# Experts stage of a two-layer transformer kernel: VectorE's update of X moves into the chunk's own units, the gate and the mix move two units later, and two PSUM tenants change banks

## The chip, the cores and the metric

The kernel runs on one core of one Trainium2 chip. The metric is the device time in microseconds of one execution. Five engines run side by side and meet only at semaphores: TensorE (PE), VectorE (DVE), ScalarE (ACT), GpSimd (POOL) and SyncE (SP), which here issues the DMAs.

## The reference, cut to what matters

The input is 4096 tokens of 128 channels. Six stages follow each other: a gated feed-forward, a time-mixing block, the feed-forward again, the experts block, a causal flow attention, and the experts block again. Only the experts block is touched. It runs twice, as stage 4 and as stage 6:

```
xn = layernorm(x) * gamma + beta                     # x is itself a layernorm of the running X
abel_out = gelu(xn @ abel_w + abel_b)
topw, topi = top_k(xn @ moe_gate_w + moe_gate_b, 2)  # softmax over the two
h  = gelu(einsum(xn, ew1) + eb1)                     # 8 experts, 256 hidden each
eo = einsum(h, ew2) + eb2
moe_out = sum over experts of eo * weight
for i in range(3): moe_out = moe_out @ expm(gens[i])
gate  = sigmoid(concat(abel_out, moe_out) @ gc_w + gc_b)
mixed = abel_out * (1 - gate) + moe_out * gate
X = X + 0.5 * (layernorm(X) + mixed)
```

## The kernel before, in words

All of X stays in SBUF, as 32 tiles of 128 tokens. A stage works through eight chunks of 512 tokens. One step of the experts stage holds three chunks at once: it works on chunk i (`mid`), prepares chunk i+1 (`lead`) and finishes chunk i-1 (`lag`). So a stage has a step with `lead` alone, a first step with `lead` and `mid` (called step 0 below), six full steps (a loop of three passes with two steps each), a step without `lead` (step 7), and a step with `lag` alone.

A step has 16 units u, one for each half of an expert's hidden layer. Each engine runs its own instruction list in order, written out by hand unit by unit. The stream of unit u passes through four engines:

- PE: three fp16 matmuls of 128x512, the first product, here mm1(u), into one of the PSUM banks 0 to 4.
- ACT: gelu(u) (L1005), in place in PSUM.
- DVE: hw(u) (L1329), the gelu times the expert's weight, PSUM to SBUF.
- ACT: high(u) (L997), the fp16 part of hw(u). It stands one unit later in ACT's list, so ACT's order is gelu(u), high(u-1).
- POOL: low(u) (L794), what the fp16 part left over. Both inputs and the output lie in SBUF.
- PE: the second product of unit u-6, three more fp16 matmuls, into bank 5.

Around this stream stand the pieces that the change touches:

- Routing of chunk i+1. PE turns its normalised tile (L1571, `turn_chunk`) in unit 1, ACT copies it (L1000, L1001), DVE takes the low part (L1339), PE makes the logits (L1684) in unit 3. DVE finds the two best experts in unit 4 (L1361 to L1371), compares with an iota in unit 6 (L1374 twice, L1376, L1377: four small dependent operations with both inputs in SBUF, called the compare block below) and forms the weights in unit 7 (L1381, L1383). PE turns the weights in unit 10 (L1696), DVE copies them (L1394), and SP spreads them by DMA through DRAM.
- Gate and mix of chunk i-1. DVE forms `dm` in unit 3 (L1322) and `gs` in unit 5 (L1335, two SBUF inputs). PE sums over channels in unit 8 (L1677), ACT takes the tanh in unit 9 (L1017). DVE forms the mix `m` and then `r` in unit 10 (L1353, L1356), PE turns `r` in unit 12 (L1691), and DVE adds it to X in unit 13 (L1215), in stage 4 with the statistics of the next norm (L1178).
- X times `keep` plus `shift` (L1347): four operations for each chunk, on DVE in units 8, 11, 12 and 14, for chunk i+1.
- PE makes the `abel` product (three matmuls) in unit 12, behind the turn of `r`. ACT reads it in unit 13.
- ACT normalises chunk i+2 in units 10, 11, 12 and 15 (L911).

Bank 6 holds the turned tile, then the gate, then the mix and the turned `r`. Bank 7 holds the logits, then the turned weights, then the `abel` product.

Of the kernel before, what the change touches and what calls it, by code (L numbers as in the profile page):

```python
# [5 lines left out]
ALU = mybir.AluOpType  # L6
# [9 lines left out]
P = 128  # L16
# [126 lines left out]
def macaron_kernel(nc, ins, out):  # L143
# [12 lines left out]
    with ctx:  # L156
# [693 lines left out]
        def _(act):  # L850
# [141 lines left out]
            def experts(S, first, number):  # L992
                def step(i, p, lead, mid, lag, onward):
# [4 lines left out]
                    def copies(i):  # L998
                        act.wait_ge(S.tr, i + 2)
                        A(mo.xn, bank[6][:, :], ACT.Copy).then_inc(S.xn, 1)  # L1000
                        A(mo.xhi[:, 1 - p, :], bank[6][:, :], ACT.Copy).then_inc(S.xhi, 1)  # L1001
                    for u in range(NU):
# [10 lines left out]
                        if onward and u in (10, 11, 12, 15):  # L1013
                            normalise(i + 2, p, S.z, first, number, [(10, 11, 12, 15).index(u)])
                        if lag and u == 9:
                            act.wait_ge(S.gate, i)
                            A(bank[6][:, :], bank[6][:, :], ACT.Tanh, scale=0.5, bias=gcbh[:, :]).then_inc(S.tg, 1)  # L1017
# [74 lines left out]
        def _(dve):  # L1092
# [213 lines left out]
            def experts(S, first, number):  # L1306
# [3 lines left out]

                ZADD = (8, 11, 12, 14)

                def step(i, p, lead, mid, lag):
# [3 lines left out]
                    for u in range(NU):  # L1317
# [13 lines left out]

                        if lag and u == 5:
                            dve.wait_ge(S.dm, i)
                            dve.wait_ge(S.g0, i)
                            STT(out=mo.gs, in0=mo.dm, scalar=gcw[:, 1:2], in1=mo.g0[:, n, :], op0=ALU.mult,  # L1335
                                op1=ALU.add).then_inc(S.gs, 1)
                        if lead and u == 3:
                            dve.wait_ge(S.xhi, i + 2)
                            TT(mo.xlo[:, n, :], bank[6][:, :], mo.xhi[:, n, :], ALU.subtract).then_inc(S.xlo, 1)  # L1339
                        if lead and u in ZADD:  # L1340
                            if u == ZADD[0]:
                                dve.wait_ge(S.z, i + 2)
                                if isinstance(i, int) and i < first + 1:
                                    dve.wait_ge(LN.rstd, 4 * number - (3 if i + 1 == first else 0))
                            k = tile_of(i + 1 - first, ZADD.index(u), number)
                            tile, c = X[:, bass.ds(k * P, P)], bass.ds(k, 1)
                            last = TS(tile, tile, keep[:, c], shift[:, c], ALU.mult, ALU.add)  # L1347
                            if u == ZADD[-1]:
                                last.then_inc(S.zadd, 1)
                        if lag and u == 10:  # L1350

                            dve.wait_ge(S.tg, i)
                            STT(out=bank[6][:, :], in0=bank[6][:, :], scalar=1.0, in1=mo.dm, op0=ALU.add,  # L1353
                                op1=ALU.mult).then_inc(S.m, 1)
                            dve.wait_ge(S.m, i)
                            STT(out=mo.r, in0=bank[6][:, :], scalar=0.5, in1=mo.ab[:, n, :], op0=ALU.mult,  # L1356
                                op1=ALU.add).then_inc(S.r, 1)
                        if lead and u == 4:
                            own.at(i + 1)
                            dve.wait_ge(S.logits, i + 2)  # L1360
                            own.link(TT(mo.lgs, bank[7][:, 0:TILES * E].rearrange("p (t e) -> p t e", e=E),  # L1361
                                        gate_b4[:, :, :], ALU.add), wait_apart)
# [8 lines left out]
                            own.link(dve.tensor_copy(mo.topf, mo.topi))  # L1371
                        if lead and u == 6:
                            for m in range(2):
# [3 lines left out]
                            own.link(TT(mo.diff, mo.eq[:, 0, :, :], mo.eq[:, 1, :, :], ALU.subtract))  # L1377
                        if lead and u == 7:
                            dve.wait_ge(S.th, i + 2)
# [3 lines left out]
                            TT(mo.wd, mo.wd, mo.sum, ALU.add).then_inc(S.wpair, 1)  # L1383
                        if lag and u == 13:
                            dve.wait_ge(S.rT, i)
# [97 lines left out]
        def _(pe):  # L1483
# [158 lines left out]
            def experts(S, first, number):  # L1642
# [3 lines left out]
                def step(i, p, lead, mid, lag):  # L1646
# [11 lines left out]
                    for u in range(NU):  # L1658
# [10 lines left out]
                        if lead and u == 1:  # L1669
                            after(pe, S.x, i)  # L1670
                            turn_chunk(Z, n, S.z, i + 2, S.tr, 6)
                        if lag and u == 8:

                            pe.wait_ge(S.gs, i)
                            if lead:
                                pe.wait_ge(S.xlo, i + 2)
                            mm(bank[6][:, :], ones128[:, :], mo.gs, start=True, stop=True).then_inc(S.gate, 1)  # L1677
                        if lead and u == 3:
                            pe.wait_ge(S.xn, i + 2)
                            if mid:  # L1680
                                pe.wait_ge(S.wT, i + 1)
                            after(pe, S.abel, i)
                            for t in range(TILES):
                                last = mm(bank[7][:, t * E:(t + 1) * E], mo.xn[:, t * P:(t + 1) * P], gate_g[:, :],  # L1684
                                          start=True, stop=True)
                            last.then_inc(S.logits, 1)
                        if lag and u == 12:
                            pe.wait_ge(S.r, i)
# [163 lines left out]
```

## Time and profile before

| | us |
|---|---|
| median of 3 runs | 1015.31 |
| lowest and highest of them | 1014.34 and 1016.78 |
| time of the profiled execution | 1016.21 |
| its span, first to last instruction | 1014.5 |
| PE busy in the span | 849.1 |
| DVE, ACT, POOL busy | 721.6, 647.5, 605.8 |
| first experts stage, about | 314 to 544 |
| second experts stage, about | 783 to 1012 |

The profile is of one execution. A row of the timeline gives the start, the duration, the engine, the source line, what is written and read, and in square brackets the idle time of the engine before it with what ended it. A matmul row lasts longer than the distance to the next one, because matmuls overlap; distances between starts are what counts.

### The profile page before, as it was taken

How to read it: one execution, taken by the hardware profiler on the slowest of the kernel's cores; microseconds unless marked ns; L12 is line 12 of the kernel's file. 1: busy time of each engine (PE TensorE's matmuls, PEld its weight loads, DVE VectorE, ACT ScalarE, POOL GpSimd, SP SyncE). 2: the span in 40 equal slices, each digit the busy share in tenths (PEclk: the TensorE clock that was granted, in tenths of full speed). 3: DMA queues.
4: the chain of work that ended last, by engine and by line, in shares of the span. 5: the costliest groups of instructions: out<-in, count | busy, mean ns of one | idle time of the engine just before them, and what ended most of it. 6: DMA issues, size and time to landing. Idle time of an engine off the chain costs nothing.

```text
span 1014.5 us, 14076 instructions
## 1 busy us (share of the span) xinstructions
PE 849.1 (84%) x3821; PEld 452.7 (45%) x3830; DVE 721.6 (71%) x1549; ACT 647.5 (64%) x1169; POOL 605.8 (60%) x611
## 2 busy tenths in 40 slices
PE   7879677677965999999995688888886899999997
PEld 6734233364432444444443355555543344444442
DVE  6945479955564877888863277777776788878884
ACT  3177499958745888788783443333322787878874
POOL 2164776557458766666675254444457766666674
PEclk9999799959997999999997799999997999999998
DMA  8000000000002222211120000000000312232220
GB/s 211 11 2 0 0 0 1 1 1 1 0 0 84 84 85 84 83 61 55 56 80 0 1 0 1 1 1 1 1 1 1 122 56 85 93 94 94 94 94 22
DMA packets 27407, 42.10 MB, mean 42 GB/s; under 512 B 5321, under 2 KB 19037, under 8 KB 27357
## 3 DMA queue, kind: packets, MB, share of 16 engines
q1 hardware_dynamic: 27356, 41.52, 12.6%
q8 instruction: 21, 0.34, 0.1%
q14 instruction: 30, 0.24, 0.1%
HBM read 39.15 MB, written 2.36 MB: 41 GB/s over the span
## 4 chain that ended last, share of the span: by engine, by line
PE 32%; issue 22%; DVE 20%; POOL 14%; ACT 10%; SPq 1%; DVEq 0%; POOLq 0%; ACTq 0%; DMA 0%
PE bank L1488 7%; PE bank L1490 6%; PE bank L1489 6%; POOL arena L814 5%; POOL arena L758 4%; DVE arena L1329 3%; PE bank L1714 3%; ACT bank L1005 3%; DVE arena L1376 1%; POOL rstd L716 1%; DVE arena L1374 1%; PE bank L1691 1%; ACT arena L997 1%; DVE arena L1335 1%; PE bank L1684 1%
## 5 line engine op out<-in xcount | busy, mean ns | idle before, releaser
L794 POOL TENSOR_TENSOR arena<-arena 128x512 f16<-128x512 f32 x256 | 296.4, 1170 | 127.5 <-ACT arena L997 125.5
L1329 DVE TENSOR_TENSOR arena<-bank,arena 128x512 f32<-128x512 f32 x256 | 173.3, 685 | 75.0 <-ACT bank L1005 58.6
L997 ACT ACTIVATE arena<-arena 128x512 f16<-128x512 f32 x256 | 160.9, 628 | 71.8 <-DVE arena L1329 70.9
L1005 ACT ACTIVATE bank<-bank,eb 128x512 f32<-128x512 f32 x256 | 166.6, 655 | 15.5 <-PE bank L1490 15.3
L821 POOL TENSOR_TENSOR arena<-arena 128x512 f32<-128x512 f32 (+1 forms) x24 | 32.7, 1372 | 117.7 <-DVE arena L1452 90.0
L1488 PE MATMUL bank<-arena,ew1hi 128*128 128x512 f16 x256 | 98.5, 385 | 1.8 <-DVE arena L1329 1.8
L1489 PE MATMUL bank<-arena,ew1hi 128*128 128x512 f16 x256 | 98.4, 384 | 0.0
L1488 PE MATMUL bank<-arena,ew2hi 128*128 128x512 f16 x256 | 97.3, 380 | 0.8 <-POOL arena L794 0.6
L1490 PE MATMUL bank<-arena,ew1lo 128*128 128x512 f16 x256 | 97.9, 382 | 0.0
L1489 PE MATMUL bank<-arena,ew2hi 128*128 128x512 f16 x256 | 97.3, 380 | 0.0
L1490 PE MATMUL bank<-arena,ew2lo 128*128 128x512 f16 x256 | 97.3, 380 | 0.0
L758 POOL TENSOR_TENSOR arena<-arena 128x512 f16<-128x512 f32 x48 | 54.9, 1158 | 54.8 <-ACT arena L925 54.8
L1721 PE MATMUL bank<-arena,until 128*128 128x512 f32 x128 | 62.9, 615 | 14.2 <-DVE arena L1408 13.1
L1488 PE MATMUL bank<-arena,f0hi 128*128 128x512 f16 x144 | 55.3, 384 | 19.4 <-POOL arena L758 13.5
L814 POOL TENSOR_TENSOR arena<-arena 128x1024 f32<-128x1024 f32 x32 | 61.7, 1951 | 0.0
L1419 DVE SCALAR_TENSOR_TENSOR arena<-arena,bank 128x1024 f32<-128x1024 f32 x16 | 19.5, 1221 | 55.2 <-PE bank L1714 55.2
L1239 DVE SCALAR_TENSOR_TENSOR arena<-bank,arena 128x512 f32<-128x512 f32 x48 | 33.0, 690 | 32.9 <-ACT arena L932 28.2
L911 ACT ACTIVATE Z<-X,nbias,rstd 128x128 f32<-128x128 f32 (+1 forms) x128 | 52.5, 487 | 5.4 <-POOL pool_spare L729 5.4
L1490 PE MATMUL bank<-arena,f0lo 128*128 128x512 f16 x144 | 55.3, 384 | 0.0
L1489 PE MATMUL bank<-arena,f0hi 128*128 128x512 f16 x144 | 55.3, 384 | 0.0
L1571 PE MATMUL bank<-ident,Z 128*128 128x128 f32 x192 | 31.2, 288 | 28.4 <-ACT Z L911 16.0
L1408 DVE TENSOR_TENSOR arena<-bank,arena 128x512 f32<-128x512 f32 x64 | 42.5, 686 | 11.1 <-PE bank L1721 11.1
(273 smaller groups left out, 1873.9 us busy)
## 6 DMA issues: line engine op xcount, KB each, us to landing
arena<-wrows SPq DMA_DIRECT2D x64, 512.0 KB, 5.6
X<-in_L_attn_x_dram SPq DMA_DIRECT2D x8, 256.0 KB, 4.5
out_dram<-X SPq DMA_DIRECT2D x8, 256.0 KB, 6.8
arena<-in_L_ffn_ew_dram SPq DMA_DIRECT2D x2, 512.0 KB, 6.7
arena<-in_L_ffn_ew_dram SPq DMA_DIRECT2D x1, 1024.0 KB
wrows<-arena SPq DMA_DIRECT2D x16, 16.0 KB
arena<-in_L_ffn_gens_dram SPq DMA_DIRECT2D x1, 192.0 KB, 2.5
arena<-in_L_ffn_w_gate_dram SPq DMA_DIRECT2D x1, 192.0 KB, 3.0
```

The source lines that it names most:

```text
L758: pool.tensor_tensor(f0.hlo[:, u, :], f0.h[:, u % 2, :], f0.hhi[:, u, :], ALU.subtract).then_inc(S.hlo, 1)
L794: pool.tensor_tensor(mo.hlo[:, u % 8, :], mo.hw[:, u % 4, :], mo.hhi[:, u % 8, :], ALU.subtract).then_inc(S.hlo, 1)
L814: pool.tensor_tensor(fl.kv[:, b, :].rearrange("p (h m d) -> p h m d", d=HD, m=HD), key.to_broadcast([P, HEADS, HD, HD]), value.to_broadcas ...
L911: last = A(Z[:, zp, t * P:(t + 1) * P], X[:, bass.ds(tile * P, P)], ACT.Identity, bias=bias[:, bass.ds(tile, 1)], scale=scale[:, bass.ds(t ...
L997: A(mo.hhi[:, u % 8, :], mo.hw[:, u % 4, :], ACT.Copy).then_inc(S.hhi, 1)
L1005: A(bank[MM1_BANK[u]][:, :], bank[MM1_BANK[u]][:, :], ACT.Gelu, scale=1.0 / WS, bias=eb1[:, u:u + 1]).then_inc(S.gelu, 1)
L1329: TT(mo.hw[:, u % 4, :], bank[MM1_BANK[u]][:, :], mo.wB[:, p, u // EB, :], ALU.mult)\
L1408: TT(fl.prod[:, b % 2, h * CH:(h + 1) * CH].rearrange("p (h m d) -> p h m d", d=HD, m=HD), bank[5 + h].rearrange("p (h m d) -> p h m d", d ...
L1488: mm(dst, whi, xhi, start=start, stop=False, skip_group_check=True)
L1489: mm(dst, whi, xlo, start=False, stop=False, skip_group_check=True)
L1490: return mm(dst, wlo, xhi, start=False, stop=stop, skip_group_check=True)
L1721: mm(bank[5 + h], until[:, :], fl.kv[:, b, h * CH:(h + 1) * CH], start=True, stop=True)\
```

## The change

- On DVE the four X updates move to units 0, 1, 2 and 9 and belong to the chunk in work: they are done in steps with `mid`, not in steps with `lead`. The wait for the norm's scale factors moves with them.
- `gs` moves from unit 5 to unit 6, the gate's matmul from unit 8 to 10, its tanh from 9 to 11, `m` from 10 to 12, `r` from 10 to 13, the turn of `r` from 12 to 14, the addition to X from 13 to 15.
- The compare block moves from unit 6 to 7, the weights from unit 7 to 8. Their turn on PE stays in unit 10.
- The turned tile goes to bank 7 and the logits to bank 6. The waits that guard the banks move with them.

```diff
@@ ScalarE
-                        A(mo.xn, bank[6][:, :], ACT.Copy).then_inc(S.xn, 1)
-                        A(mo.xhi[:, 1 - p, :], bank[6][:, :], ACT.Copy).then_inc(S.xhi, 1)
+                        A(mo.xn, bank[7][:, :], ACT.Copy).then_inc(S.xn, 1)
+                        A(mo.xhi[:, 1 - p, :], bank[7][:, :], ACT.Copy).then_inc(S.xhi, 1)
-                        if lag and u == 9:
+                        if lag and u == 11:
                             act.wait_ge(S.gate, i)
                             A(bank[6][:, :], bank[6][:, :], ACT.Tanh, scale=0.5, bias=gcbh[:, :]).then_inc(S.tg, 1)
@@ VectorE
-                ZADD = (8, 11, 12, 14)
+                ZADD = (0, 1, 2, 9)
-                        if lag and u == 5:
+                        if lag and u == 6:
                             dve.wait_ge(S.dm, i)
                             dve.wait_ge(S.g0, i)
                             STT(out=mo.gs, in0=mo.dm, scalar=gcw[:, 1:2], in1=mo.g0[:, n, :], op0=ALU.mult,
                                 op1=ALU.add).then_inc(S.gs, 1)
-                            TT(mo.xlo[:, n, :], bank[6][:, :], mo.xhi[:, n, :], ALU.subtract).then_inc(S.xlo, 1)
-                        if lead and u in ZADD:
+                            TT(mo.xlo[:, n, :], bank[7][:, :], mo.xhi[:, n, :], ALU.subtract).then_inc(S.xlo, 1)
+                        if mid and u in ZADD:
+                            if isinstance(i, int) and i == first and u in (ZADD[0], ZADD[-1]):
+                                dve.wait_ge(LN.rstd, 4 * (number - 1) + 1 if u == 0 else 4 * number)
                             if u == ZADD[0]:
-                                dve.wait_ge(S.z, i + 2)
-                                if isinstance(i, int) and i < first + 1:
-                                    dve.wait_ge(LN.rstd, 4 * number - (3 if i + 1 == first else 0))
-                            k = tile_of(i + 1 - first, ZADD.index(u), number)
+                                dve.wait_ge(S.z, i + 1)
+                            k = tile_of(i - first, ZADD.index(u), number)
-                        if lag and u == 10:
+                        if lag and u == 12:
 
                             dve.wait_ge(S.tg, i)
                             STT(out=bank[6][:, :], in0=bank[6][:, :], scalar=1.0, in1=mo.dm, op0=ALU.add,
                                 op1=ALU.mult).then_inc(S.m, 1)
+                        if lag and u == 13:
                             dve.wait_ge(S.m, i)
                             STT(out=mo.r, in0=bank[6][:, :], scalar=0.5, in1=mo.ab[:, n, :], op0=ALU.mult,
                                 op1=ALU.add).then_inc(S.r, 1)
-                            own.link(TT(mo.lgs, bank[7][:, 0:TILES * E].rearrange("p (t e) -> p t e", e=E),
+                            own.link(TT(mo.lgs, bank[6][:, 0:TILES * E].rearrange("p (t e) -> p t e", e=E),
-                        if lead and u == 6:
+                        if lead and u == 7:
                             for m in range(2):
                                 own.link(TT(mo.eq[:, m, :, :], iota8[:, :, :],
                                             mo.topf[:, :, m:m + 1].to_broadcast([P, TILES, E]), ALU.is_equal))
                             own.link(TT(mo.sum, mo.eq[:, 0, :, :], mo.eq[:, 1, :, :], ALU.add))
                             own.link(TT(mo.diff, mo.eq[:, 0, :, :], mo.eq[:, 1, :, :], ALU.subtract))
-                        if lead and u == 7:
+                        if lead and u == 8:
                             dve.wait_ge(S.th, i + 2)
-                        if lag and u == 13:
+                        if lag and u == NU - 1:
                             dve.wait_ge(S.rT, i)
                             dve.wait_ge(S.zadd, i)
@@ TensorE
                         if lead and u == 1:
-                            after(pe, S.x, i)
-                            turn_chunk(Z, n, S.z, i + 2, S.tr, 6)
-                        if lag and u == 8:
+                            after(pe, S.abel, i)
+                            if mid:
+                                pe.wait_ge(S.wT, i + 1)
+                            turn_chunk(Z, n, S.z, i + 2, S.tr, 7)
+                        if lag and u == 10:
 
                             pe.wait_ge(S.gs, i)
                             if lead:
-                                pe.wait_ge(S.xlo, i + 2)
+                                pe.wait_ge(S.dtop, i + 2)
                             mm(bank[6][:, :], ones128[:, :], mo.gs, start=True, stop=True).then_inc(S.gate, 1)
                         if lead and u == 3:
                             pe.wait_ge(S.xn, i + 2)
-                            if mid:
-                                pe.wait_ge(S.wT, i + 1)
-                            after(pe, S.abel, i)
+                            after(pe, S.x, i)
                             for t in range(TILES):
-                                last = mm(bank[7][:, t * E:(t + 1) * E], mo.xn[:, t * P:(t + 1) * P], gate_g[:, :],
+                                last = mm(bank[6][:, t * E:(t + 1) * E], mo.xn[:, t * P:(t + 1) * P], gate_g[:, :],
                                           start=True, stop=True)
-                        if lag and u == 12:
+                        if lag and u == 14:
                             pe.wait_ge(S.r, i)
```

## Rows read from the trace of the kernel before

**Rows 1.** Windows: us of one step; PE, PEld, DVE, ACT, POOL busy; PEclk; DMA.
```profile
386.43:414.02 27.59, 25.79 (x124) 12.33 (x123) 22.20 (x54) 22.43 (x43) 18.62 (x17) 1.00 0.21 77
```

**Rows 2.** Waits of PE over five full steps, 358.84 to 496.63.
```profile
PE bank L1691 <- DVE arena L1356: 7.1, 5, 1.4
```

**Rows 3.** The chain that ended last, in one full step: start, us, what.
```profile
407.27 0.67 ACT bank L1005
...
415.47 0.70 DVE arena L1329
...
416.20 0.04 ACT arena L997
...
420.41 0.70 DVE arena L1356
...
421.16 0.66 PE bank L1691 x4
```

**Rows 4.** Timeline of DVE in the same full step.
```profile
405.81 0.69 DVE L1322 SCALAR_TENSOR_TENSOR arena<-bank,arena 128x512 f32<-128x512 f32 x1 [1.11 <-PE bank L1490]
...
407.96 0.69 DVE L1329 TENSOR_TENSOR arena<-bank,arena 128x512 f32<-128x512 f32 x1 [0.26 <-ACT bank L1005]
...
411.65 0.74 DVE L1335 SCALAR_TENSOR_TENSOR arena<-arena,gcw 128x512 f32<-128x512 f32 x1
412.31 0.68 DVE L1329 TENSOR_TENSOR arena<-bank,arena 128x512 f32<-128x512 f32 x1
412.92 1.07 DVE L1374 TENSOR_TENSOR arena<-iota,arena 128x32 f32<-128x32 f32 x2
414.02 1.03 DVE L1376 TENSOR_TENSOR arena<-arena 128x32 f32<-128x32 f32 x1
415.09 0.19 DVE L1377 TENSOR_TENSOR arena<-arena 128x32 f32<-128x32 f32 x1
```

**Rows 5.** Timeline of ACT in the same full step.
```profile
412.48 0.64 ACT L1005 ACTIVATE bank<-bank,eb 128x512 f32<-128x512 f32 x1
...
413.64 0.64 ACT L1005 ACTIVATE bank<-bank,eb 128x512 f32<-128x512 f32 x1
...
418.96 0.63 ACT L997 ACTIVATE arena<-arena 128x512 f16<-128x512 f32 x1
419.48 0.49 ACT L911 ACTIVATE Z<-X,nbias,rr 128x128 f32 x1
419.87 0.66 ACT L1005 ACTIVATE bank<-bank,eb 128x512 f32<-128x512 f32 x1
420.44 0.63 ACT L997 ACTIVATE arena<-arena 128x512 f16<-128x512 f32 x1
```

**Rows 6.** Timeline of PE: in step 0, then in the same full step.
```profile
335.14 0.60 PE L1696 MATMUL bank<-ident,arena 128*8 128x128 f32 x4
...
416.54 0.60 PE L1696 MATMUL bank<-ident,arena 128*8 128x128 f32 x4 [0.38 <-DVE arena L1383]
...
421.75 0.39 PE L1488 MATMUL bank<-arena,abhi 128*128 128x512 f16 x1
...
422.40 0.38 PE L1488 MATMUL bank<-arena,ew1hi 128*128 128x512 f16 x1
```

**Rows 7.** Timeline of POOL: in step 0, the full step, and step 7.
```profile
331.44 2.35 POOL L794 TENSOR_TENSOR arena<-arena 128x512 f16<-128x512 f32 x2 [0.39 <-ACT arena L997]
...
412.56 2.45 POOL L794 TENSOR_TENSOR arena<-arena 128x512 f16<-128x512 f32 x2 [1.74 <-ACT arena L997]
...
517.61 3.84 POOL L794 TENSOR_TENSOR arena<-arena 128x512 f16<-128x512 f32 x3 [0.24 <-ACT arena L997]
```

**Rows 8.** Timeline of DVE: in step 0, and in step 7.
```profile
332.72 1.11 DVE L1377 TENSOR_TENSOR arena<-arena 128x32 f32<-128x32 f32 x1
...
518.72 1.71 DVE L1335 SCALAR_TENSOR_TENSOR arena<-arena,gcw 128x512 f32<-128x512 f32 x1
```

**Rows 9.** The line L1347: duration in ns, least, median, most.
```profile
L1347 DVE TENSOR_SCALAR X<-X,keep,shift x64: 325/706/1262, 313.5 to 975.8; - x48, 128x128 f32<-128x128 f32 x16
```

## The prediction

> **What bounds the kernel now.** I read four views: the page, the windows of one step, PE's waits, then the chain that ended last with the timelines beside it. On the page PE is busy for 849.1 of 1014.5 us (the table above), so what a reordering can win is PE's idle time. The change touches 12 full steps, six in each experts stage, and a few steps at their edges. A full step lasts 27.59 us, PE is busy in 25.79 of it at a granted clock of 1.00 [rows 1]. The 1.80 us left are mainly two stalls of PE: 1.4 us each time for the turn of `r`, which waits for DVE, five times in five steps [rows 2], and 0.38 us for the turn of the weights [rows 6]. The ceiling of any gain is thus 12 x 1.80 = 21.6 us.
>
> Why is `r` late? The chain [rows 3] starts at gelu(4), 407.27, runs through DVE (best two, hw(5), `gs`, hw(6), the compare block), reaches hw(7) at 415.47, passes to ACT as high(7) at 416.20, then tanh and gelu(10), and returns to DVE for hw(10), `m`, and `r` at 420.41; PE turns it at 421.16. From there PE runs without a gap to the next gelu(4) at 407.27 + 27.59 = 434.86. The loop is 13.89 us of DVE and ACT plus 13.70 us of PE. What lengthens or shortens it changes each full step by as much.
>
> **The change part by part.** I walk the new lists through the same step, from the same gelu(4) at 407.27.
>
> *PE's half.* Both products of units 13 and 14, and `abel`, which stood behind the turn of `r`, now stand ahead of it. These are five triples of 0.65 us (421.75 to 422.40 is one, [rows 6]): the half from the turn to the next gelu(4) becomes 13.70 - 3.25 = 10.45 us. The gate's matmul moves from unit 8 to 10, in front of a turn for which PE waits anyway: nothing.
>
> *DVE's part.* Up to 411.65 nothing changes. There `gs` stands now, 0.66 long, and then hw(6), 0.61 long [rows 4]. The two change places: hw(6) at 411.65, `gs` at 412.26. hw(7) needs gelu(7), which ACT starts at 412.48 [rows 5]; gelu to hw is 0.69 (407.27 to 407.96, [rows 3, 4]), so it stands at 413.17, where before it came at 415.47. The compare block starts at 413.78. Today it takes from 412.92 to hw(7) at 415.47, 2.55 us [rows 3, 4]. Call this time B. hw(8) then starts at 413.78 + B, and the turn of the weights comes at hw(8) + 1.07 (now 415.47 to 416.54, [rows 3, 6]).
>
> *ACT's part.* high(8) follows hw(8) by 0.73 (as 416.20 follows 415.47). Then ACT must do high(8), gelu(10), high(9), normalise, gelu(11), high(10), normalise, tanh, gelu(12), high(11), normalise, and start gelu(13), because hw(13) stands ahead of `r` in DVE's list. From start to start a high takes 0.52, a normalise 0.39, a gelu 0.57 [rows 5], and I take the tanh as a gelu: 4 x 0.52 + 3 x 0.39 + 4 x 0.57 = 5.53. Then 0.69 to hw(13), 0.61 for it, and 0.75 from `r` to its turn (420.41 to 421.16). From hw(8) to the turn of `r` it is 0.73 + 5.53 + 0.69 + 0.61 + 0.75 = 8.31 us.
>
> *The new loop* is 10.45 + (413.78 - 407.27) + B + 8.31 = 25.27 + B, equal to today's 27.59 at B = 2.32. PE today reaches the turn of `r` at 421.16 - 1.42 = 419.74, 3.20 behind the turn of the weights; with the five triples it would reach it at hw(8) + 1.07 + 3.20 + 3.25 = hw(8) + 7.52. So about 0.8 us of stall stay there, and the turn of the weights, which PE reaches at 416.54 - 0.38 = 416.16, finds one too. The stall is not removed, it is split.
>
> *What is B?* The block is four dependent operations. Free, one takes 0.19 [rows 4]; four with their gaps and the way to hw give B = 1.1, the lower bound. Beside POOL's low() they last until POOL's instruction ends: today the first L1374 until low(5) ends, L1376 1.03 us until low(6) ends at 412.56 + 2.45 = 415.01, and L1377 0.19 because POOL has no work then [rows 4, 7]. In step 0, with POOL at work from 331.44 to 333.79, L1377 too lasts 1.11 us [rows 7, 8]. In the new order POOL does have a third piece: high(7) follows gelu(8) at 413.64 + 0.57 = 414.21, lasts 0.63 [rows 5], and low(7) is ready at about 414.95, before low(6) ends. low(5), low(6) and low(7) run back to back, and each may hold an operation of the block. If low(5) starts at 412.56 as today, low(7) ends at about 416.2 and hw(8) comes at 416.6, B = 2.8. If `gs`, now at 412.26, delays low(5) to about 412.95, hw(8) comes at 416.95, B = 3.2. That `gs` can cost POOL time is seen in step 7: three low() with it among them take 3.84 us, where two take 2.35, and `gs` itself 1.71 [rows 7, 8]. If each of the four operations met a low() of its own, B would be about 3.4, the upper bound. I take B = 3.0, between the two cases of three low(). The loop is then 28.27, +0.68 us per full step, 12 x 0.68 = +8.2 us.
>
> The Trainium skill (SBUF — State Buffer, Who interferes with whom) says that a VectorE instruction with two SBUF inputs and a GpSimd instruction that reads SBUF exclude each other for the whole instruction, the one that starts first winning. The trace agrees (1.03 us where 0.19 is the free duration). By that rule `gs`, first at 412.26, blocks low(5), and the sum would go by B = 3.2: 12 x 0.88 = 10.6 us in place of 8.2.
>
> *X updates.* One takes 0.33 us free and up to 1.26 us held [rows 9]. DVE's idle time in the units ahead of `dm` ends with 1.11 us right before it, and hw(4) has 0.26 us more to spare [rows 4]. I put the first update at no cost, and of the other two one held, 1.2 us, which pushes `dm` by about 0.1: nothing reaches hw(4). With that cover gone, it would be up to 1.2 us a step. The update in unit 9 delays hw(10), which ACT wants about 1 us later: nothing. Units 8, 11, 12 and 14 lose theirs, but DVE waits for ACT there: nothing gained.
>
> *Banks and unit 15.* The turned tile now waits for the copy of the weights and for `abel` of the step before, both done more than a unit earlier. The logits wait for X's addition in unit 15, two PE units ahead or more. The addition and its statistics, now behind hw(15), share DVE's idle time ahead of `dm`. All three: nothing.
>
> *Edges.* In step 0 the turn of the weights finds no wait now (335.14, [rows 6]). With hw(7) ahead of the block (0.61) and one more held operation (1.11 - 0.19) it comes up to 1.5 us later; I estimate that later small waits absorb half of it, +0.8 per stage. The X updates of step 0 meet POOL's norm chain, estimate +0.5 in all. In step 7 no block exists, and the turn of `r` (421.16 to 421.75, 0.59) leaves the way of mm1(13): -0.5 per stage. The DMAs' issue follows the weights, up to a unit later, and they have most of a step to land: nothing. Sum: 1.6 + 0.5 - 1.0 = +1.1 us.
>
> **Sum.** 8.2 + 1.1 = +9.3 us. Against the profiled execution, 1016.2 us (span 1014.5 plus 1.7 around it), that makes 1025.5. That execution is 0.9 above the median of the runs, so on the median's scale it is 1015.3 + 9.3 = 1024.6 us.
>
> **The rivals.**
> *Faster: the block slips ahead of low(7).* low(7) is ready at 414.95 and low(6) ends at 415.01, a margin of 0.06 us. If L1377 gets in first, low(7) holds nothing, hw(8) comes at about 415.7, B = 1.9, and the sum is 12 x (1.9 - 2.32) = -5.0, with the edges -3.9: 1011.4. For it: today one operation alone is held for a full low(). Against it: in step 0 the operation behind a held one was held again. It decides below B = 2.3; its floor, B = 1.1, would give -14.6 + 1.1: 1001.8, which I leave out of the range because low(5) and low(6) do run then.
> *No change: the block costs what it costs now.* B = 2.3 to 2.5: 0 to 2.2 us and the edges, 1016 to 1018.6, of which half is within the bound of "same". For it: the same four operations beside the same low(5) and low(6).
> *Slower by more: every gap is taken.* B = 3.4, and held X updates push hw(4) by 0.2: 12 x 1.28 + 1.1 = 16.5: 1031.8. For it: `gs` lies just before low(5), and L1347's median of 0.71 us says that half of the updates are held. Against it: low(8) can't start before hw(8), so a fourth low() is not there.
>
> **How the numbers follow.** The forecast, B from 2.6 to 3.3, has 0.60 (1019.8 to 1028.2); slower by more 0.09; no change 0.13; faster 0.18. The range 1010 to 1029 leaves out about 0.1 on either side. A measurement of this kernel tells about 0.2% (2 us) from no change: faster 0.18, same 0.13, slower 0.69.
>
> **What would show it.** Right: L1376 to L1376 at 28.0 to 28.6 us; a second operation of the block at 1.0 us or more in full steps; PE's wait for the weights at about 1.7 us and for `r` at about 0.8; ACT without idle time from gelu(7) to gelu(9), then a long one before high(8). Wrong: if the wait for `r` is gone, ACT's part (5.53) is mis-sized; if the block ends within 1.9 us, the faster rival holds; if hw(4) starts later than 0.7 us behind gelu(4), the X updates are not hidden.

## The result and the profile after

The kernel after takes 1021.07 us (median of 6 runs, 1018.83 to 1024.54) against 1015.18 for the kernel before on the same chip. The ratio is 1.0057, 95% interval 1.0038 to 1.0076: the change costs 5.9 us, between 3.9 and 7.7. The forecast was 1024.6, the range 1010 to 1029, slower at 0.69.

I read the windows first. This is one full step, from one L1375 to the next (of before: [rows 1]).

```profile
412.87:440.99 28.12, 25.58 (x125) 12.46 (x124) 24.10 (x56) 22.38 (x43) 18.59 (x17) 1.00 0.21 75
```

The step is 28.12 us, where it was 27.59 and I had forecast 28.27. PE's matmuls are the same ones. Its recorded busy time is 0.21 us less (25.58 for 25.79) and its idle time 0.74 us more, and 0.53 of that shows in the step; why the busy time differs is not shown. PE's waits over five full steps, 359 to 496 (of before: [rows 2]):

```profile
PE bank L1697 <- DVE arena L1384: 8.7, 5, 1.7
PE bank L1692 <- DVE arena L1357: 4.0, 5, 0.8
```

The wait for `r` fell from 1.4 to 0.8 us; the wait for the weights rose from 0.4 to 1.7. The stall is split and its sum larger. DVE shows why (of before: [rows 4]): first the block of this step, then the X updates ahead of the next `dm`.

```profile
411.36 0.74 DVE L1335 SCALAR_TENSOR_TENSOR arena<-arena,gcw 128x512 f32<-128x512 f32 x1
412.26 0.69 DVE L1329 TENSOR_TENSOR arena<-bank,arena 128x512 f32<-128x512 f32 x1 [0.16 <-ACT bank L1005]
412.87 1.41 DVE L1375 TENSOR_TENSOR arena<-iota,arena 128x32 f32<-128x32 f32 x2
414.31 1.08 DVE L1377 TENSOR_TENSOR arena<-arena 128x32 f32<-128x32 f32 x1
415.43 0.19 DVE L1378 TENSOR_TENSOR arena<-arena 128x32 f32<-128x32 f32 x1
415.84 0.69 DVE L1329 TENSOR_TENSOR arena<-bank,arena 128x512 f32<-128x512 f32 x1 [0.22 <-DVE arena L1378]
...
430.30 1.28 DVE L1347 TENSOR_SCALAR X<-X,keep,shift  x1
431.50 0.68 DVE L1329 TENSOR_TENSOR arena<-bank,arena 128x512 f32<-128x512 f32 x1
432.11 0.86 DVE L1347 TENSOR_SCALAR X<-X,keep,shift  x1
433.04 0.69 DVE L1322 SCALAR_TENSOR_TENSOR arena<-bank,arena 128x512 f32<-128x512 f32 x1
...
435.19 0.69 DVE L1329 TENSOR_TENSOR arena<-bank,arena 128x512 f32<-128x512 f32 x1 [0.26 <-ACT bank L1005]
```

POOL beside the block, then ACT's next high (of before: [rows 5, 7]):

```profile
411.66 3.68 POOL L794 TENSOR_TENSOR arena<-arena 128x512 f16<-128x512 f32 x3 [1.74 <-ACT arena L997]
```

```profile
416.56 0.63 ACT L997 ACTIVATE arena<-arena 128x512 f16<-128x512 f32 x1 [2.15 <-DVE arena L1329]
```

Three low() run back to back, 411.66 to 415.34. The first L1375 takes 0.30 us of the 1.41 and the second is held, and then L1377 is held too and ends at 415.39. Before, two low() had ended at 415.01 and L1376 at 415.05. The block ends with the run of low(); that run now holds a third. From the block's start to hw(8) it is 415.84 - 412.87 = 2.97 us, the forecast's B = 3.0. ACT then stands idle for 2.15 us. The X updates are held too (median of L1347 now 1.07 us, before 0.71, [rows 9]), but hw(4) keeps its 0.26 us of waiting for ACT: they are hidden.

The steps at the edges I measured as distances between the starts of the `ebw` matmul, which opens the second products of a chunk in unit 6 of its step and so comes once in each step (L1653 before, L1654 after):

| | before | after |
|---|---|---|
| step 0 to 1, first and second stage | 26.53, 27.66 | 27.07, 30.90 |
| between full steps, each stage | 4 x 27.59, 27.51 | 5 x 28.12 |
| step 6 to 7 | 26.27, 26.27 | 26.21, 26.21 |
| `ebw` of step 7 to the last addition to X | 26.10, 26.82 | 25.10, 25.57 |

Step 0 of the second stage is the surprise, +3.24 us. PE's timeline there, and the window of 802.7 to 804.7:

```profile
801.82 1.02 PE L1697 MATMUL bank<-ident,arena 128*8 128x128 f32 x4 [4.27 <-DVE arena L1384]
802.63 0.63 PE L1489 MATMUL bank<-arena,ew1hi 128*128 128x512 f16 x1
803.06 0.63 PE L1490 MATMUL bank<-arena,ew1hi 128*128 128x512 f16 x1
...
806.48 0.39 PE L1489 MATMUL bank<-arena,ew2hi 128*128 128x512 f16 x1
```

```profile
802.70:804.70 2.00, 2.00 (x6) 0.67 (x5) 1.91 (x3) 1.43 (x3) 1.75 (x2) 0.50 0.00 0
```

PE waited 4.27 us for the weights (before: 2.45), and then ran at a granted clock of 0.50, 1.2 in place of 2.4 GHz: matmuls start 0.43 us apart, where at full clock they start 0.22 apart, for 3.85 us. That is 1.9 us for the nine matmuls from 802.63 on, on top of 1.8 us of longer wait; the step got 3.24 us longer, so part of the two was made up later.

In all: full steps +5.4, step 0 +0.5 and +3.2, step 6 to 7 -0.1, the ends -1.0 and -1.3. From the first `ebw` to the last addition to X the two stages are 2.2 and 4.6 us longer, 6.8 together, beside 5.9 in the medians. The two profiled executions as a whole differ by only 2.6 us (1018.83 and 1016.21), because the rest was 4.2 us shorter in that of the kernel after. Of that, -2.6 lie in the fifth stage, which the change doesn't touch, +0.5 ahead of the last addition to X of the third stage, and -3.0 and +0.9 in the entries (last addition to X of the stage ahead to the first `ebw`). Over all runs of this study the entries go from 22.7 to 25.8 us and from 16.2 to 18.9, so one execution of each doesn't show what the change does to them.

### The profile page after: what moved, and what is told of

Read it like the earlier page. It is cut to its first block, busy times and chain, and to the rows that moved or that the text cites. A ratio compares the mean times of both kernels' runs of the same rounds, so it can differ in the third digit from the quotient of the medians.

```text
span 1017.1 us, 14088 instructions
## 1 busy us (share of the span) xinstructions
PE 851.5 (84%) x3830; PEld 455.8 (45%) x3830; DVE 735.1 (72%) x1549; ACT 647.0 (64%) x1169; POOL 605.0 (59%) x611
## 4 chain that ended last, share of the span: by engine, by line
POOL 28%; PE 25%; issue 21%; DVE 15%; ACT 8%; DMA 1%; SPq 1%; POOLq 1%; DVEq 0%; ACTq 0%
POOL arena L794 20%; PE bank L1715 9%; POOL arena L758 4%; PE bank L1722 3%; PE bank L1489 2%; PE bank L1491 2%; PE bank L1490 2%; DVE arena L1420 2%; POOL rstd L716 1%; DVE stats L1178 1%; DVE arena L1422 1%; ACT L1062 1%; ACT arena L1052 1%; DVE arena L1471 1%; ACT bank L1005 1%
## 5 line engine op out<-in xcount | busy, mean ns | idle before, releaser
L1329 DVE TENSOR_TENSOR arena<-bank,arena 128x512 f32<-128x512 f32 x256 | 174.5, 687 | 81.3 <-ACT bank L1005 62.4
L1489 PE MATMUL bank<-arena,f0hi 128*128 128x512 f16 x144 | 56.8, 395 | 16.6 <-POOL arena L758 13.5
L1490 PE MATMUL bank<-arena,f0hi 128*128 128x512 f16 x144 | 56.7, 394 | 0.0
L1347 DVE TENSOR_SCALAR X<-X,keep,shift (+1 forms) x64 | 56.6, 884 | 0.0
```

Source lines behind the costliest of these rows:

```text
L1329: TT(mo.hw[:, u % 4, :], bank[MM1_BANK[u]][:, :], mo.wB[:, p, u // EB, :], ALU.mult)\
L1489: mm(dst, whi, xhi, start=start, stop=False, skip_group_check=True)
L1490: mm(dst, whi, xlo, start=False, stop=False, skip_group_check=True)
```

## The experiments

All ratios are to the kernel before, run on the same chip beside them. "Full step" is the distance between `ebw` starts.

### e1: the compare block and the weights back in units 6 and 7

```diff
-                        if lead and u == 7:
+                        if lead and u == 6:
                             for m in range(2):
...
-                        if lead and u == 8:
+                        if lead and u == 7:
                             dve.wait_ge(S.th, i + 2)
```

> The changed kernel with the compare block back in unit 6 and the weights back in unit 7; nothing else undone. Main theory (a full step is the loop gelu(4), DVE, compare block, ACT's row of highs and gelus, r, turn of r): hw(7) comes at 8.2 us behind gelu(4), high(7) and gelu(9) return into the row in front of r, and the step is about 28.0 us against 28.12, so ten steps give back 1.4 us; the weights' turn waits 0.8 us less, so the first step of the second stage keeps its clock and gives back about 2 us more: 1017 to 1018 us. Rival (the X updates of units 0 to 2, held by POOL, cost the time): nothing changes, 1021 us. Rival (the late weights cost the time): the whole loss goes, 1015 us.

1018.42 us, ratio 1.0029 (1.0012 to 1.0046); full step 28.32, step 0 26.35 and 28.74. The full step got longer, not shorter. DVE:

```profile
411.56 2.26 DVE L1375 TENSOR_TENSOR arena<-iota,arena 128x32 f32<-128x32 f32 x2
413.85 0.19 DVE L1377 TENSOR_TENSOR arena<-arena 128x32 f32<-128x32 f32 x1
```

Here both L1375 are held. In the kernel before one of the pair got in between two low() (1.07 us for the two, [rows 4]), where POOL stood idle for 0.10 us. Here that gap is gone: low(5) takes 1.45 us, where it took 1.16, since `gs` in unit 6 still runs when it starts, and low(6) follows at once. So even in its old place the block is not safe: 2.90 us from its start to hw(7), where it was 2.55. The time still fell against the kernel after, since the wait of 4.27 us in step 0 is 2.71 here, and that step 2.2 us shorter. (I had expected the clock to hold there; it fell all the same, 1.1 us after the wait.) The block's later place is thus worth -0.2 us in a full step, and costs 0.7 and 2.2 us in the two steps 0.

### e2 and e4: ACT's row shorter, or `r` a unit earlier

e2 puts the four normalise operations in units 5 and 8; e4 computes `r` right behind `m`, in unit 12.

```diff
-                        if onward and u in (10, 11, 12, 15):
-                            normalise(i + 2, p, S.z, first, number, [(10, 11, 12, 15).index(u)])
+                        if onward and u in (5, 8):
+                            normalise(i + 2, p, S.z, first, number, [0, 1] if u == 5 else [2, 3])
```

> The changed kernel with ScalarE's four normalise operations moved from units 10, 11, 12 and 15 to units 5 and 8, two each, where ScalarE waits for VectorE. Main theory: three of them (0.39 us each) stand in the row in front of r; without them PE's wait for r of 0.80 us is gone and the step falls to about 27.3 us, ten steps 8 us: 1013 us. Rival (the X updates or the late weights cost the time): no change, 1021 us.

> The changed kernel with r directly behind m in unit 12, so that gelu(13) and hw(13) are out of the row in front of r. Main theory: r comes about 0.75 us earlier, PE's wait for r falls from 0.80 to under 0.1 us, the step falls to about 27.4 us: 1014 us. Rival (the late weights alone set the step): 1021 us.

e2: 1013.40 us, ratio 0.9975 (0.9964 to 0.9985), full step 27.46. e4: 1013.46, ratio 0.9976 (0.9967 to 0.9985), full step 27.38. In both the wait for `r` is gone and the wait for the weights is still 1.74 us. Both expectations were met. Either one alone turns the change from slower to faster than before by 0.2%: the forecast's row of ACT and its wait for gelu(13) were each on the way to `r`. Step 0 of the second stage kept its wait of 4.27 us and lasted 30.3 us.

### e3: half of the block's inputs in PSUM

`topf` and `eq[0]` go to free columns of bank 7, so that no operation of the block reads two arrays in SBUF.

```diff
+                topf = bank[7][:, 256:256 + TILES * E].rearrange("p (t e) -> p t e", e=E)
+                eq = (bank[7][:, 320:320 + TILES * E].rearrange("p (t e) -> p t e", e=E), mo.eq[:, 1, :, :])
...
-                            own.link(dve.tensor_copy(mo.topf, mo.topi))
+                            own.link(dve.tensor_copy(topf, mo.topi))
```

> The changed kernel with the index as float and one of the two comparisons kept in bank 7 in place of SBUF, so that none of the compare block's four operations has two SBUF inputs. Main theory (three of the four are held by low() of POOL): the block falls from 2.97 us to about 1.3, both waits of PE nearly vanish, the step falls to 26.0 to 26.4 us: 999 to 1003 us. Rival (the block's length is dependence latency, not the hold): the block stays near 3 us and the time at 1021 us.

1009.18 us, ratio 0.9933 (0.9920 to 0.9946); full step 27.32, step 0 25.70 and 26.91. Right in sign, a miss in size. DVE:

```profile
412.08 0.19 DVE L1381 TENSOR_TENSOR arena<-bank,arena 128x32 f32<-128x32 f32 x1
412.49 0.69 DVE L1332 TENSOR_TENSOR arena<-bank,arena 128x512 f32<-128x512 f32 x1 [0.22 <-DVE arena L1381]
413.10 0.84 DVE L1385 TENSOR_TENSOR arena<-arena 128x32 f32<-128x32 f32 x1
413.98 1.15 DVE L1387 TENSOR_TENSOR arena<-arena 128x32 f32<-128x32 f32 x1
```

From its start to hw(8) the block took 1.07 us, the 1.1 of a free one. But with hw(8) so early POOL ran four low() in a row, and the hold moved to the next two operations with both inputs in SBUF, those of the weights: 1.99 us where they took 0.4. They stand ahead of hw(9) and of the turn of the weights. I had put them at nothing.

### e7 and e8: no small operation with two SBUF inputs

e7 also puts `diff` and the first `wd` in bank 7. e8 adds the edit of e2.

```diff
-                            own.link(TT(mo.wd, mo.diff, share, ALU.mult))
+                            own.link(TT(wd, diff, share, ALU.mult))
...
-                            TT(mo.wd, mo.wd, mo.sum, ALU.add).then_inc(S.wpair, 1)
+                            TT(mo.wd, wd, mo.sum, ALU.add).then_inc(S.wpair, 1)
```

> The kernel after, with the compare block and the two operations of the weights all moved so that each has at most one wide operand in SBUF (topf, eq[0], diff and the first wd go to bank 7). Theory (each held operation is one with two SBUF inputs beside low(), and the 1.6 us that the two operations of the weights lost in the run before stand ahead of hw(9)): all seven small operations at 0.2 us, no wait for the turn of the weights, r earlier by up to 1.6 us, PE's floor of 25.8 us nearly reached: full step 25.8 to 26.4, 992 to 999 us. Rival (ACT's row from gelu(7) to tanh sets the step by itself once DVE isn't late): wait for r stays at 0.6 or more, full step 26.5 to 27.1, 1000 to 1007 us.

> The run without two SBUF inputs, and the four normalise operations in units 5 and 8. If DVE was the bound there, nothing is left to win: within 2 us of that run. If ACT's row sets the end of r, the three normalise operations that leave it (1.2 us) show: full step at 25.8 to 26.0 and 990 to 996 us.

e7: 989.64 us, ratio 0.9751 (0.9738 to 0.9763), full step 25.89. e8: 988.21, ratio 0.9731 (0.9718 to 0.9743), full step 25.66, the fastest of this study; both are 2 us below what I had expected of them. e7 on DVE, on POOL (low(5) to low(7)) and in the windows:

```profile
408.26 0.18 DVE L1379 TENSOR_TENSOR bank<-iota,bank 128x32 f32<-128x32 f32 x1
...
409.35 0.69 DVE L1333 TENSOR_TENSOR arena<-bank,arena 128x512 f32<-128x512 f32 x1 [0.22 <-DVE bank L1382]
409.95 0.19 DVE L1386 TENSOR_TENSOR bank<-bank,arena 128x32 f32<-128x32 f32 x1
410.18 0.19 DVE L1388 TENSOR_TENSOR arena<-bank,arena 128x32 f32<-128x32 f32 x1
```

```profile
407.06 3.69 POOL L794 TENSOR_TENSOR arena<-arena 128x512 f16<-128x512 f32 x3 [1.40 <-ACT arena L997]
```

```profile
403.20:429.09 25.89, 25.42 (x124) 12.53 (x123) 21.88 (x55) 22.38 (x43) 18.60 (x16) 1.00 0.23 82
```

POOL still runs three low() back to back, beside operations that now take 0.19 us each: for these small operations it is the second SBUF input that decides, not DVE beside POOL as such. No wait for the weights is left, 0.5 us for `r`, and PE is busy in 25.42 of 25.89 us. e8 takes 0.23 us more out of the step, as far as ACT's row was on the way; by the medians the two are 1.4 us apart, within the 2 us that I had set for "nothing is left to win", and their intervals overlap. So that gain is seen in the step alone.

The Trainium skill (SBUF — State Buffer, Who interferes with whom) says that a DVE instruction with at most one SBUF input, outside the modes that use both ports, does not contend with GpSimd. The trace agrees for the seven operations here, 0.18 to 0.20 us.

### e5 and e6: the change in two parts

e5 is the kernel before with only the X updates moved (`ZADD` and its waits, as in the diff above). e6 has the rest of the change, with the X updates at their old places and the block in units 6 and 7; it is e1 with the X updates back.

> The kernel before with one part of the change: the four X updates go to units 0, 1, 2 and 9 of the chunk in work; block, gate, mix and banks stay where they were. Theory (the X updates hide in DVE's idle time): full step 27.6 us as before, hw(4) at most 0.7 us behind gelu(4), the lead-only step and step 7 each a little shorter since no X update stands in them; 1013 to 1015.5 us. Rival (held updates push dm and hw(4), and that is part of the slowdown): full step 27.8 to 28.1, 1017 to 1021.

> The kernel after with the X updates at their old places (units 8, 11, 12 and 14 of the chunk to come) and the compare block back in units 6 and 7: gate, mix, turn of r, X add and banks alone are changed. If the parts add up, this is the run with the block back (28.32 us a step) with nothing from the X updates: full step 28.2 to 28.4, stages 1 to 2 us longer at their ends, 1018.5 to 1020.5 us. Rival: the X updates of units 0 to 2 cost something in a full step, then this step is shorter, 27.6 to 28.0, and the run is at 1013 to 1016.

e5: 1016.22 us, ratio 1.0001 (0.9991 to 1.0011), full step 27.68, which is 0.7 us above the time that I had expected and 0.1 above the step. e6: 1050.65, ratio 1.0345 (1.0331 to 1.0358), most full steps 31.22 where I had expected 28.3: both readings on record were missed. The parts don't add up. e6 on DVE, ahead of `r`:

```profile
428.17 1.22 DVE L1347 TENSOR_SCALAR X<-X,keep,shift  x1
429.61 0.69 DVE L1329 TENSOR_TENSOR arena<-bank,arena 128x512 f32<-128x512 f32 x1 [0.22 <-ACT bank L1005]
430.22 1.22 DVE L1347 TENSOR_SCALAR X<-X,keep,shift  x1
431.36 0.69 DVE L1353 SCALAR_TENSOR_TENSOR bank<-bank,arena 128x512 f32<-128x512 f32 x1
```

The X updates of units 11 and 12 stood behind `r` before. With gate and mix two units later they stand ahead of `m`, held for 1.22 us each. PE at the turn of `r`:

```profile
402.08 1.02 PE L1692 MATMUL bank<-ident,arena 128*128 128x128 f32 x4 [2.70 <-DVE arena L1357]
402.89 0.63 PE L1489 MATMUL bank<-arena,ew1hi 128*128 128x512 f16 x1
```

```profile
403.20:405.20 2.00, 2.00 (x6) 0.76 (x5) 0.30 (x2) 0.79 (x2) 0.12 (x1) 0.50 0.68 272
```

From `ebw` to the turn of `r` it is 18.09 us (e1: 16.87), and from there to the next `ebw` 13.13 (e1: 11.45). So +1.22 is the later `r` and +1.68 the clock. PE waits 2.70 us at this place ten times, and runs at 1.2 GHz behind or within eight of them. Once in each stage it doesn't:

```profile
495.18 0.66 PE L1692 MATMUL bank<-ident,arena 128*128 128x128 f32 x4 [2.70 <-DVE arena L1357]
495.67 0.38 PE L1489 MATMUL bank<-arena,ew1hi 128*128 128x512 f16 x1
```

Those two steps last 29.53 us, 1.69 less than 31.22, which gives the clock's price a second time. Moving the X updates is worth nothing by itself (e5), and 1.2 us a step, 2.9 where the clock falls, once gate and mix are later: it is what makes the rest of the change affordable.

### e9: `gs` back in unit 5

```diff
-                        if lag and u == 6:
+                        if lag and u == 5:
                             dve.wait_ge(S.dm, i)
```

> The kernel after with gs alone back in unit 5, ahead of hw(6), as before the change. In the kernel after three low() that follow gs last 3.68 us together, and in the run without two SBUF inputs, where nothing else competes, three take 3.47. Theory (gs at 411.36 keeps low(5) waiting, as the prediction's B = 3.0 against 2.8 had it): the three low() end 0.2 to 0.3 us earlier, and the block and the full step with them: 27.8 to 27.95 us, 1017.5 to 1019.5 us. Rival (low(5) starts when high(5) is done, gs or not): 28.1 us a step and 1020 to 1022 us.

1020.17 us, ratio 1.0044 (1.0029 to 1.0060); full step 27.97. POOL and DVE:

```profile
413.06 3.53 POOL L794 TENSOR_TENSOR arena<-arena 128x512 f16<-128x512 f32 x3 [1.74 <-ACT arena L997]
```

```profile
414.26 1.26 DVE L1375 TENSOR_TENSOR arena<-iota,arena 128x32 f32<-128x32 f32 x2
...
417.08 0.69 DVE L1329 TENSOR_TENSOR arena<-bank,arena 128x512 f32<-128x512 f32 x1 [0.22 <-DVE arena L1378]
```

Three low() last 3.53 in place of 3.68 us, the block to hw(8) 2.82 in place of 2.97, and the step is 0.15 shorter. `gs` does cost POOL time, 0.15 of the 0.4 us that lay between the two cases of B. The step is just above the 27.95 expected. The median is above the expected 1019.5 too, within the range of the rival, and by the medians this run and the kernel after are not told apart, so the theory rests on the rows. The expectation took 3.47 us from a later three low() of e7; the same three, low(5) to low(7), take 3.69 there, as `gs` stands in unit 6 in e7 too.

### e10 to e12: the same cure for the kernel before

e10 has the seven operations of e7 in the kernel before; e11 adds the normalise operations in units 5 and 8; e12 is e10 with the X updates of the change.

> The kernel before with the same seven operations given at most one wide operand in SBUF. Theory (the block's holds are on the way to the turn of r there too): the block falls from 2.55 to 1.1 us, r comes 1.4 us earlier, full step 26.1 to 26.3, 996 to 1000 us; the change is then worth 0.2 to 0.4 us a step, as more units lie between m, r and the turn, and goes from slower to faster. Rival (before is limited by ACT's row as soon as the block is short, and r in unit 12 keeps a wait of 0.8 us or more): 26.6 to 27.0, 1003 to 1008 us.

> The kernel before, without two SBUF inputs in the seven operations and with the four normalise operations in units 5 and 8. Theory (what is left of the wait for r there is ACT's row): full step 25.8, 988 to 992 us, so that the change by itself is worth nothing once both are gone. Rival (the turn of r in unit 12 stays late, the change's two units are needed): 26.0 to 26.6 us a step, 994 to 1002 us.

> The kernel before without two SBUF inputs in the seven operations (989.3 us, 25.75 us a step), and with the one part of the change that cost nothing by itself: the X updates in units 0, 1, 2 and 9 of the chunk in work. Theory (they hide in DVE's idle time, and the lead-only step and step 7 lose theirs): full step 25.75 us still, and the ends of the stages shorter by what the change's were, up to 1 us each: 987.5 to 989 us. Rival (with a step 1.8 us shorter the idle time ahead of dm no longer covers the held ones): 25.9 to 26.1 us a step, 990 to 993 us.

| | median | ratio, 95% | full step | wait for `r` |
|---|---|---|---|---|
| e10 | 989.28 | 0.9750 (0.9730 to 0.9769) | 25.75 | 0.23 |
| e11 | 998.41 | 0.9833 (0.9816 to 0.9849) | 26.50 | 0.98 |
| e12 | 992.38 | 0.9770 (0.9751 to 0.9789) | 25.83 | 0.31 |

e10 did better than both of its forecasts, and its span is that of e7 (987.5 and 987.7 us). Without the holds the change is worth nothing: its full step is even 0.14 us longer. e11 is a miss with the wrong sign. It falls into the range of its rival, though not by the rival's reason, a late turn in unit 12, for e10 has that place too. ACT in e10, then in e11:

```profile
410.54 0.64 ACT L1005 ACTIVATE bank<-bank,eb 128x512 f32<-128x512 f32 x1
411.11 0.62 ACT L997 ACTIVATE arena<-arena 128x512 f16<-128x512 f32 x1
411.63 0.65 ACT L1017 ACTIVATE bank<-bank,gcbh 128x512 f32<-128x512 f32 x1
```

```profile
409.86 0.86 ACT L911 ACTIVATE Z<-X,nbias,rr 128x128 f32 x2
410.62 0.63 ACT L1005 ACTIVATE bank<-bank,eb 128x512 f32<-128x512 f32 x1
411.19 0.62 ACT L997 ACTIVATE arena<-arena 128x512 f16<-128x512 f32 x1
411.71 0.64 ACT L1017 ACTIVATE bank<-bank,gcbh 128x512 f32<-128x512 f32 x1
```

In the order of before no normalise stands ahead of the tanh, since `r` is done by unit 10. The early place puts two there (unit 8), 0.76 us, and the step is 0.75 us longer. In the order of after (e2, e8) the same edit takes some away. In e12 the X updates cost 0.08 us a step, as in e5 (27.68 against 27.59); the expectation that they hide was wrong by that, and the median lies in the range of the rival. The one in unit 9 is held for 1.24 us right ahead of hw(10) and `m`, and the wait for `r` is 0.08 longer. By their intervals e10 and e12 are not told apart.

## Why the prediction was right

**The loop.** Right in each half, measured from gelu(4) at 406.37 (hw(4) at 407.06 less 0.69): to hw(8) 9.47 us (forecast 9.51), from there to the turn of `r` 8.30 (8.31), to the next gelu(4) 10.35 (10.45). The sum is 28.12 for 28.27. The 10.45 was off by 0.1: the part from the turn of `r` on became 3.35 us shorter, not 3.25.

**B.** 2.97 for 3.0, and e9 shows the two cases between which I took it: 2.82 with `gs` out of low(5)'s way (I had 2.8), 2.97 with it (I had 3.2 for a low(5) pushed back to the end of `gs`). `gs` did not push low(5)'s recorded start back. It made low(5) longer, here beside the one of before:

```profile
411.66 1.45 POOL L794 TENSOR_TENSOR arena<-arena 128x512 f16<-128x512 f32 x1 [1.74 <-ACT arena L997]
```

```profile
412.56 1.16 POOL L794 TENSOR_TENSOR arena<-arena 128x512 f16<-128x512 f32 x1 [1.74 <-ACT arena L997]
```

That is 0.29 us for the 0.39 of my second case, of which 0.15 is left at the end of the three, as POOL's gap of 0.10 us behind low(5) closed. So 3.0, a middle between two cases and no mechanism of its own, came close in part by luck. The sum by the Trainium skill's rule (SBUF — State Buffer, Who interferes with whom), as I had used it, went by 3.2, and the measurement is nearer to what I took. In kind its rule shows in the row above, 1.45 for 1.16. That B matters at all is shown by e3 and e7: B = 1.07 and 1.09 there, and PE waits for little as soon as the weights are free as well. The third low() was there, as forecast, but no third operation was held for a whole low(): the block starts as low(5) is ending, and the two that are held stand beside low(6) and low(7), 1.08 us each, where before it was 0.85 and 1.03.

**The stall is split.** 1.74 and 0.80 us for the forecast 1.7 and 0.8. ACT ran without a gap from gelu(7) to gelu(9) and then waited 2.15 us. The X updates were hidden: hw(4) at 0.69 us behind gelu(4).

**Where the 9.3 was too much.** Full steps: 12 x 0.68 = 8.2 forecast, 5.3 measured (+5.4 and -0.1 in the table). I counted 12 full steps, but step 6 has no normalise (ACT's last one in the first stage starts at 482.8, in step 5), so ACT's row is 3 x 0.39 = 1.17 us shorter and the stall of 0.8 for `r` is not there: 10 steps carry the loss, and step 6 to 7 gains 0.06. The other part is 0.53 for 0.68. This is the step of the sum that failed, by 2.9 us.

**The edges.** +1.6 for the two steps 0 forecast, +3.8 measured. The clock, which I had left out, is 1.9 of it. +0.5 for the X updates there: the entries can't show it. -1.0 for the steps 7: -2.3. That the edges sum to +1.5, for the forecast's +1.1, is luck: these two terms were off by 2.2 and 1.3 in opposite directions.

**The ceiling.** I had put it at 12 x 1.80 = 21.6 us. It was too low: e10 has the work of the kernel before and is 25.8 us faster. Its full step, 25.75 us, is below the 25.79 of busy time that I took for a floor (PE is recorded busy for 25.42 in e7), and its steps 0 are 0.8 and 1.9 us shorter too.

**The rivals.** The faster one (the block slips ahead of low(7)) did not happen; its mechanism is real, and e1 shows the other side of it, where no operation slipped in. "No change" is outside the interval, whose lower end is 3.9 us. The larger loss, with a hold on each operation, did not happen either.

## What to carry to other kernels

When small dependent DVE operations sit beside long POOL operations, look at each for a second SBUF input before moving any of them. Here the move cost 0.6%, and giving seven tiny operations one input in PSUM won 2.5%, in either order. A hold that is removed moves to the next operation of the same kind, so cure the whole chain (e3 to e7: 27.32 to 25.89 us a step). And an operation's place is good or bad only with what stands around it: the same normalise places won 0.66 us a step in the order of after (e2), 0.23 there without the holds (e8), and lost 0.75 in the order of before, also without them (e11).

## What the runs showed of the hardware

- PE's clock fell to 1.2 GHz beside waits of 4.27 us (the kernel after, e2, e4 and e9) and 2.71 (e1, 1.1 us after the wait had ended), all in step 0 of the second stage. In e6 it fell beside eight of the ten waits of 2.70 us in full steps, and about 1 us after each of the two of 1.94. It did not fall in step 0 of the second stage with 2.74 us (e3), 2.45 (before) and 2.71 (e5, the length of e1's), nor with 2.90 in step 0 of the first stage (e2). So the length of one wait doesn't decide it alone; what else does was not separated. One fall costs 1.7 to 1.9 us. The Trainium skill (TensorE: Matmul & The Clock Gate, Part 1) says that the clock has two levels and follows how busy PE has been; the trace agrees with the levels, 0.50 and 1.00.
- A DVE operation of 0.19 us took up to 1.03 to 1.15 us beside low() with two SBUF inputs, and 0.18 to 0.20 with one in PSUM. The X updates have a single SBUF input and were held as well, 0.33 us free and up to 1.29: the one at 430.30 above ends with a low() at 431.5.
- The copy to `topf` reads one array in SBUF. Written to SBUF it took 0.54 us and ended at 409.96, with a low() that ended at 409.92 (the kernel after); written to PSUM it took 0.20, with a low() running too (e10).
- POOL is held as well, and its record hides it: low(5) starts while `gs` (two SBUF inputs) runs, and is recorded at 1.45 us for 1.16, with its start where it was.
